# The convolution's seventeenth tap as a float32 product of its own, added in PSUM to x, from the fifth pair on

**Profiler page.** How to read it: one execution, slowest core, us unless ns; L and a number is a source line. 1 busy time by engine, 2 the same in 40 slices (tenths; PEclk the granted TensorE clock), 3 DMA queues, 4 the chain that set the end, 5 groups by cost and what they waited for, 6 DMA issues and landing times.

```text
span 401.1 us, 7115 instructions
## 1 busy us (share of the span) xinstructions
PE 381.1 (95%) x2355; PEld 335.0 (84%) x2355; DVE 354.4 (88%) x743; ACT 270.9 (68%) x541; POOL 192.3 (48%) x363
## 2 busy tenths in 40 slices
PE   7899998999999999999999999999999999999884
PEld 6899876898788888898888988898889988888653
DVE  6889988899979998899979998899979997795795
ACT  2756466677776778767776778768786777757253
POOL 6362044382626636382635627282645726280624
PEclk9999999999999999999999999999999999999998
DMA  8922121120304021220303021303002020000001
GB/s 234 218 35 49 34 50 30 26 54 29 78 27 80 26 48 36 48 58 29 79 28 78 28 38 43 81 0 79 2 28 53 28 53 2 26 0 29 0 28 52
DMA packets 66441, 19.47 MB, mean 49 GB/s; under 512 B 59699, under 2 KB 66246, under 8 KB 66278
## 3 DMA queue, kind: packets, MB, share of 16 engines
q1 hardware_dynamic: 66110, 17.77, 19.0%
q10 hardware_dynamic: 168, 1.12, 0.8%
q0 software_dynamic: 128, 0.13, 0.4%
HBM read 14.82 MB, written 4.19 MB: 47 GB/s over the span
## 4 chain that ended last, share of the span: by engine, by line
DVE 43%; PE 33%; issue 11%; ACT 7%; POOL 3%; DMA 1%; SPq 1%; DVEq 0%; ACTq 0%
PE ps L1473 6%; PE ps L1475 6%; PE ps L1474 6%; PE ps L1681 5%; DVE yc L1115 4%; DVE st L1196 3%; DVE yT L1189 2%; DVE r_t L1187 2%; DVE st L1202 2%; POOL rstd L600 2%; DVE g L1064 2%; DVE r_t L1179 2%; DVE r_t L1182 2%; DVE amask L1158 2%; ACT x L839 2%
## 5 line engine op out<-in xcount | busy, mean ns | idle before, releaser
L1473 PE MATMUL ps<-v_hi,w_hi 128*128 128x256 f32 x272 | 81.1, 298 | 1.7 <-ACT ghn L805 1.0
L1474 PE MATMUL ps<-v_lo,w_hi 128*128 128x256 f32 x272 | 77.6, 285 | 0.0
L1475 PE MATMUL ps<-v_hi,w_lo 128*128 128x256 f32 x272 | 77.4, 285 | 0.0
L647 POOL TENSOR_TENSOR r_t<-xT,r_t 128x512 f32<-128x512 f32 x15 | 19.2, 1279 | 95.9 <-ACT r_t L816 95.9
L1473 PEld LDWEIGHTS ps<-v_hi,w_hi 128*128 128x128 f32 x272 | 51.3, 189 | 5.7 <-DVE v_lo L1087 1.4
L1474 PEld LDWEIGHTS ps<-v_lo,w_hi 128*128 128x128 f32 x272 | 51.4, 189 | 0.3
L1475 PEld LDWEIGHTS ps<-v_hi,w_lo 128*128 128x128 f32 x272 | 51.4, 189 | 0.0
L607 POOL TENSOR_TENSOR late<-x,b_row 128x512 f32<-128x512 f32 x14 | 18.1, 1294 | 36.0 <-DVE v_t L1053 36.0
L613 POOL TENSOR_TENSOR adjT<-adjT,diag 128x512 f32<-128x512 f32 x16 | 20.8, 1300 | 28.7 <-DVE yT L1189 28.5
L1115 DVE SCALAR_TENSOR_TENSOR yc<-m_pm,ls,yc 128x512 f32<-128x512 f32 x48 | 34.1, 751 | 0.0
L600 POOL TENSOR_TENSOR rstd<-var,minus_half 128x4 f32<-128x4 f32 x29 | 33.9, 1168 | 0.0
(11 more groups left out here) (224 smaller groups left out, 1158.0 us busy)
## 6 DMA issues: line engine op xcount, KB each, us to landing
adj_sq<-in_adj_dram SPq DMA_DIRECT2D x64, 128.0 KB, 2.8
out_dram<-late SPq DMA_DIRECT2D x15, 256.0 KB, 2.1
x_in<-in_x_dram SPq DMA_DIRECT2D x48, 64.0 KB, 2.4
late<-in_L_gnn_conv_w_dram ACTq DMA_DIRECT2D x1, 1088.0 KB, 5.6
x_in<-in_x_dram SPq DMA_DIRECT2D x4, 256.0 KB, 5.7
ih_nat<-in_L_gnn_w_ih_dram SPq DMA_DIRECT2D x1, 384.0 KB, 3.8
gin<-in_L_gnn_W_dram SPq DMA_DIRECT2D x2, 128.0 KB, 3.2
out_dram<-late SPq DMA_DIRECT2D x2, 128.0 KB, 2.0
```

What stands on the lines that cost most here:

```text
L1473: pe.matmul(dst, w_hi[:, block_, :], moving_hi, start=start, stop=False)
L1474: pe.matmul(dst, w_hi[:, block_, :], moving_lo, start=False, stop=False)
L1475: return pe.matmul(dst, w_lo[:, block_, :], moving_hi, start=False, stop=stop)
```

**Old kernel.**

- time, median of three: 403.57 us
- profiled execution, own time: 403.19 us
- profiled execution, span: 401.1 us
- TensorE granted clock, mean: 0.996 of full speed
- TensorE busy: 381.1 us (95%)
- VectorE busy: 354.4 us (88%)
- ScalarE busy: 270.9 us (68%)
- GpSimd busy: 192.3 us (48%)
- point products, 272 of each of the three parts: 81.1, 77.6 and 77.4 us
- chain that ended last: VectorE 43%, TensorE 33%, issue 11%, ScalarE 7%

**Task.**

```python
# first layer (GRU-like), per batch
h = relu(bn1(conv1x1(xc)))                    # xc = x transposed: channels x nodes
h = bn2(conv1d(h, conv2_w, 17 taps, pad 8))   # the convolution of this change
x_conv = relu(h + xc)
s = x @ w_se.T + b_se
A = exp(-|s_n - s_m|^2)                       # times mask
x_nmp = A @ relu(x @ w_msg.T + b_msg)
gi = [x_conv, x_nmp] @ w_ih.T + b_ih
gh = x @ w_hh.T + b_hh
r, z = sigmoid(gi_r + gh_r), sigmoid(gi_z + gh_z)
x1 = layernorm(x + (1 - z) * tanh(gi_n + r * gh_n) + z * x)
# second layer
h = (1 + eps) * x1 + adj @ x1
out = layernorm(x1 + relu(h @ W1 + b1) @ W2 + b2)
```

**Change tried.** For the points of quads 2 to 7 the fifth group is left out. The seventeenth tap, scaled by the second batch norm's factor on GpSimd, is turned once on TensorE and copied to SBUF by ScalarE, all in the first pair; it stays float32. For each pair k from the fifth (k = 4) on, ScalarE copies x to the PSUM bank GZ (`seed_x`) at the end of pair k-3, and TensorE adds in pair k-2 one float32 product for each of the two batches (`last_tap`), the first after the turn of the rows and the second after the distances. ScalarE then copies the bank with the shift added into `yc` (`add_shift`), in place of `shift_x`. The gates of pair k-2 that use GZ wait for that copy.

```diff
--- before.py
+++ after.py
@@ -46,6 +46,8 @@
     NATURAL = AHEAD + 1
     SEEDED = 3
     AT_ONCE = 2
+
+    DIRECT = 4
     assert D == P and M == P and HID == 2 * P and TAPS == 17 and PAIRS % 2 == 0 and PAIRS >= 6
 
     ALPHAS = (1.0, 2.0, 0.5)
@@ -124,6 +126,9 @@
         gin1_hi = sb("gin1_hi", [P, HID], F32R)
         gin1_lo = sb("gin1_lo", [P, HID], F32R)
         gin2 = sb("gin2", [P, 2, D])
+
+        tap_nat = msg_nat
+        tap = hh_nat[:, 0, :]
         bn_r = sb("bn_r", [P, 2])
         bn_scale = sb("bn_scale", [P, 2])
         bn_shift = sb("bn_shift", [P, 2])
@@ -281,6 +286,11 @@
         x_hi_ready = sem("x_hi_ready")
         h1_ready = sem("h1_ready")
         xs_ready = sem("xs_ready")
+        tap_scaled = sem("tap_scaled")
+        tap_turned = sem("tap_turned")
+        tap_ready = sem("tap_ready")
+        x_seeded = sem("x_seeded")
+        tap_done = sem("tap_done")
         msg_ready = sem("msg_ready")
         rows_ready = sem("rows_ready")
         msg_seeded = sem("msg_seeded")
@@ -423,6 +433,10 @@
             return 2 <= i < PAIRS - 1
 
 
+        def direct(i):
+            return i + 2 if DIRECT <= i + 2 < PAIRS else None
+
+
         def wait_xT(engine, k):
             if k < NATURAL:
                 engine.wait_ge(xT_ready, k + 1)
@@ -626,6 +640,10 @@
             pool.tensor_scalar(b_rs[:], b_rz[:, 0:1], 0.5, 0.0, ALU.mult, ALU.add)
             pool.tensor_scalar(b_zs[:], b_rz[:, 1:2], -0.5, 0.0, ALU.mult, ALU.add).then_inc(setup_done, 1)
             pool.tensor_tensor(diag[:], ident[:], eps1[:].to_broadcast([P, P]), ALU.mult).then_inc(eps_ready, 1)
+            pool.wait_ge(conv2_loaded, 16)
+            pool.wait_ge(msgse_turned, 1)
+            pool.tensor_tensor(tap_nat[:], conv2_nat[:, :, TAPS - 1], bn_scale[:, 1:2].to_broadcast([P, P]), ALU.mult)\
+                .then_inc(tap_scaled, 1)
 
             for i in range(PAIRS - 1):
                 if i >= 1:
@@ -724,10 +742,21 @@
                 wait_xT(act, k)
                 if k == 0:
                     act.wait_ge(bn_ready, 2)
-                if k >= 4:
-                    act.wait_ge(xc_ready, k - 3)
                 act.activation(yc[(k // 2) % 2][:, k % 2, :], xT[k % T_RING][:], ACT.Identity,
                                bias=bn_shift[:, 1:2]).then_inc(xs_ready, 1)
+
+            def seed_x(k):
+
+                wait_xT(act, k)
+                act.wait_ge(z_tanh, k - 2)
+                act.activation(ps[:, GZ, :], xT[k % T_RING][:], ACT.Copy).then_inc(x_seeded, 1)
+
+            def add_shift(k):
+
+                act.wait_ge(tap_done, k - DIRECT + 1)
+                act.wait_ge(xc_ready, k - 3)
+                act.activation(yc[(k // 2) % 2][:, k % 2, :], ps[:, GZ, :], ACT.Identity, bias=bn_shift[:, 1:2])\
+                    .then_inc(xs_ready, 1)
 
             def seed_messages(k):
 
@@ -923,10 +952,14 @@
                 if i == 0:
                     copy_wave(7)
                     copy_x(head(i))
+                if direct(i) is not None and even:
+                    add_shift(direct(i))
                 if even:
                     copy_minus(q, 2)
                 else:
                     conv_first(i)
+                if direct(i) is not None and not even:
+                    add_shift(direct(i))
                 if i >= 1:
                     ln1_apply(i)
                 if in_parts(i):
@@ -953,12 +986,14 @@
                         v_first(q, 3)
                     xn_first(i)
                 if i == 0:
+                    act.wait_ge(tap_turned, 1)
+                    act.activation(tap, ps[:, DA, 3 * P:4 * P], ACT.Copy).then_inc(tap_ready, 1)
                     copy_wave(10)
                 if i >= 1 and not in_parts(i):
                     agg_first(i)
                 if i >= 2:
                     ln2_apply(i - 2, i)
-                if head(i) is not None:
+                if head(i) is not None and head(i) < DIRECT:
                     shift_x(head(i))
                 if even:
                     conv_first(i)
@@ -982,6 +1017,8 @@
                 update_gate(i)
                 if message(i) is not None:
                     relu_msg(message(i))
+                if i + 1 < PAIRS and direct(i + 1) is not None:
+                    seed_x(direct(i + 1))
 
 
             last = PAIRS - 1
@@ -1478,7 +1515,7 @@
                 return split_product(ps[:, bank, :], GATE[source] + g, moving_hi[:], moving_lo[:], start, stop)
 
             def point(q, v):
-                groups = 4 if v == INF else 5
+                groups = 4 if v == INF or 2 * q >= DIRECT else 5
                 hi = v_hi[:, v, :].rearrange("c (b j) -> c b j", b=4)
                 lo = v_lo[:, v, :].rearrange("c (b j) -> c b j", b=4)
                 dst = ps[:, POINT_BANK[v], 0:HALF].rearrange("c (b j) -> c b j", b=4)
@@ -1592,6 +1629,16 @@
                 pe.matmul(dst, conv1_hi[:], lo, start=False, stop=False)
                 pe.matmul(dst, conv1_lo[:], hi, start=False, stop=True).then_inc(conv1_done, 1)
 
+            def last_tap(k, b):
+
+                pe.wait_ge(tap_ready, 1)
+                pe.wait_ge(x_seeded, k - DIRECT + 1)
+                pe.wait_ge(h1_ready, k + 1)
+                at = (2 * (k % 2) + b) * HP + TAPS - 1
+                return pe.matmul(ps[:, GZ, b * N:(b + 1) * N].rearrange("c (p m) -> c p m", p=2), tap,
+                                 hs[:, at:at + N].rearrange("c (m p) -> c p m", p=2),
+                                 start=False, stop=True, skip_group_check=True)
+
             def messages(k):
                 if k == 0:
                     pe.wait_ge(msgse_ready, 1)
@@ -1656,6 +1703,8 @@
                     pe.wait_ge(w_split, wave_of(GATE[FROM_X]))
                     pe.wait_ge(minus_copied, 2)
                 gate_product(GNH, FROM_X, GATE_N, hi, lo, True, True).then_inc(xgate_done, 1)
+                if i + 1 < PAIRS and direct(i) is not None:
+                    pe.wait_ge(xs_ready, direct(i) + 1)
                 gate_product(GZ, FROM_X, GATE_Z, hi, lo, True, False)
 
             def x_reset_gate(i):
@@ -1809,6 +1858,8 @@
                 ahead = q + 1 if not even and q + 1 < QUADS else None
                 if i >= 1:
                     turn_lr(i)
+                if direct(i) is not None:
+                    last_tap(direct(i), 0)
                 if even:
                     point_plus(q, 1)
                 elif ahead is not None:
@@ -1822,6 +1873,8 @@
                     pe.wait_ge(h1_ready, 3)
                     turn_wave(6)
                 distances(i)
+                if direct(i) is not None:
+                    last_tap(direct(i), 1).then_inc(tap_done, 1)
                 if i == 1:
                     turn_y(i)
                 if head(i) is not None and head(i) < NATURAL:
@@ -1855,6 +1908,8 @@
                 if i == 0:
                     pe.wait_ge(amask_ready, 1)
                     turn_wave(10)
+                    pe.wait_ge(tap_scaled, 1)
+                    pe.transpose(ps[:, DA, 3 * P:4 * P], tap_nat[:], ident[:]).then_inc(tap_turned, 1)
                 if even:
                     point_infinite(q)
                 if i == 0:
```

**Forecast.** TensorE, busy 95% of the span, was taken to bound the kernel in the changed pairs. Balance -2.2, hidden -2, hand-overs +1.3 and set-up +0.5 summed to -2.4 us: 401.2 us, between 398.9 and 404.0.

**Outcome.** New time over old: 0.9960, so close to no change.

The kernel after took 401.82 us (median of six runs, 401.08 to 402.30) beside 403.30 us for the kernel before: ratio 0.9960, 95% interval 0.9950 to 0.9971. It is faster by 1.5 us. In the experiments each time stands beside that of the kernel before on the same chip, so the latter varies a little (403.40 and 403.69 us). The profiled execution took 401.63 us, its span 399.8 us.

A forecast was written before the change was run, and what follows sets the result against it.

The forecast's parts named there:

- Removed: 13.2 us of TensorE time: Quads 2 to 7, six points each: 36 fifth groups of three 256-column products left out, 0.366 us each, 13.2 us in all.
- Added: 24 products at 0.46 us: Twelve pairs gain two float32 products of 256 columns for the tap, 0.46 us each with change of form, 11.0 us.
- A balance of -2.2 us on TensorE: TensorE's removed 13.2 us against its added 11.0 us, counted as a gain of 2.2 us on the engine taken as bound.
- VectorE at 88%: Busy share of VectorE over the span, named as close behind TensorE's 95%; no term of the sum used it.
- About 2 us of the added work hidden: Tap products fall into TensorE's idle time before the turn of y (0.17 us) and an odd pair's neighbour sum (0.31 us).
- The point cut after the sum is gained whole: Odd pairs: the group cut behind the neighbour sum counts in full, while added tap products ahead of it are partly hidden.
- Hand-overs 1.3 us, set-up 0.5 us: Costs: ScalarE's copies of x into PSUM and back, 1.3 us over twelve pairs; tap's scaling, turning, copy at start, 0.5 us.
- The way to the other side: Float32 product costs 0.6 us, or TensorE waits 0.3 us for x each pair: 3.5 us more, 404.7 us; slower 0.17.

**Why the prediction was right, and where its sum was not.**

The forecast was 401.2 us, 2.4 us faster, inside 398.9 to 404.0 us; 401.82 us was measured, 1.5 us faster. The direction and the range held. Below, a group is three float32r products of 256 columns, and the length of a pair is the time from its turn of y (yT to rows, on TensorE) to the next pair's; the neighbour sum is adj @ x1.

**The main cause.** The gain comes from one group in each of six odd pairs, the one that TensorE ran behind the neighbour sum: the steady odd pair went from 22.10 to 21.76 us, and the six together by 2.1 us in the profiled executions. The steady even pair stayed at 23.2 us, because VectorE sets its pace. With that group alone put back the kernel took 404.25 us, slightly more than the 403.69 us of the kernel before on the same chip; with the same number of products put back in the even pairs it took 402.21 us.

**Removed: 13.2 us of TensorE time.** The amount was right, 36 groups at 0.366 us. But its worth was not: with the groups cut and no tap added, the kernel took 402.18 us beside 403.40 us. 1.2 us came of 13.2 (2.1 us in its profiled execution, the fastest of ten).

**Added: 24 products at 0.46 us.** Priced well. In the kernel before, the point that follows the distances starts at 194.44 us and its second product 0.23 us later. In the kernel after, the tap's product starts at 194.66 us and that second product 0.68 us later, so the tap's product cost 0.45 us. Between the turn of the rows and the other point it cost 0.61 us (0.96 us from the turn of the rows to the point's second product, where it was 0.35 us), as TensorE also waited 0.16 us for x to be in PSUM. The Trainium skill, "FP8 and Floating Point Precision" (TensorE Precision Notes), says that true float32 takes four passes through the array; the trace agrees roughly, 0.45 us against 0.122 us for a float32r product of the same size, a factor of 3.7.

**A balance of -2.2 us on TensorE.** This is the step that failed: it took TensorE as the limit of every pair. In the even pairs it and VectorE were level. VectorE was busy for 22.76 of 23.2 us there, before and after. Once TensorE had a little less to do it waited for VectorE instead: 0.3 us for `amask_lo` (the low part of the masked A) and 0.17 us for `xc_lo` (that of the convolution's output) in a steady even pair, and for neither in the same pair of the kernel before. This is shown from both sides. With one of VectorE's sums into `yc` (0.7 us) left out in each of six even pairs the kernel after fell by 2.4 us, to 399.40 us (the steady even pair by 0.33 us), and the kernel before not measurably (403.23 beside 403.40 us). The prediction named VectorE at 88% as close behind, from the average over the span, and drew nothing from it; by pair it reads 98% in the even pairs and 87% in the odd ones.

**About 2 us of the added work hidden.** Right as a mechanism, and stronger than said. In the odd pair both halves of the tap vanished in the waits for `yT` and for the normalised x: from the turn of y to the neighbour sum the odd pair takes 5.73 us before, after, and with the groups cut and no tap. The weight loads' waits for `yT` fell from 3.9 to 2.5 us between 100 and 370 us. Hiding was not a bonus on top of the balance, though: what TensorE does ahead of the neighbour sum in an odd pair is worthless to cut and, up to the idle time there, free to add.

**"The point cut after the sum is gained whole."** Right: 0.34 us gained of 0.366 us. Taken by itself, six times 0.366 us is 2.2 us, and it was the only term that brought anything.

**Hand-overs 1.3 us, set-up 0.5 us.** The hand-overs cost nothing that the odd pair's length shows: 21.76 us with them, 21.73 us with the groups cut and no tap. ScalarE's copy back fell into its wait for the normalisation, which shrank from 1.27 to 0.69 us. The start was dearer than the forecast: 0.44 us up to the turn of y in pair 2 (the third), and 0.40 us in pair 2 itself, which gets a tap while none of its groups is cut. TensorE reached its neighbour sum 7.54 us behind the turn of y there, where it was 7.13 us before.

**Why 1.5 and not 2.4 us.** Cut at each turn of y, the two profiled executions differ by +0.44 us in the start and pair 1, -2.1 us in the six odd pairs from pair 3 to 13, +0.40 us in pair 2, +0.10 us in pairs 4 and 6, and -0.1 us in the rest: -1.3 us, as the spans do. Pair 4 was 0.43 us longer and pair 6 0.33 us shorter, as GpSimd's addition ran into VectorE's sum in pair 4 of the kernel after and in pair 6 of the kernel before (below). It did so in pair 2 of the kernel after as well, but that pair is as long without it: with the group behind the sum put back in the odd pairs, the profiled execution had no such collision there and pair 2 took the same 23.62 us. So the forecast's near miss is in part luck: its balance on TensorE, -2.2 us, has nearly the size of what the six odd pairs gave for another reason, and its terms for hiding, hand-overs and set-up nearly cancel.

**The way to the other side** (a product at 0.6 us, or a wait of 0.3 us for x in each pair that is passed on) did not happen: the product cost 0.45 us, and the wait of 0.16 us for x was not passed on in the odd pair. Without the cut the added work does show: the tap with all groups kept took 410.38 us, 7.0 us more than before.

**What to carry to other kernels.**

When two engines stand near 90% over the span, cut the loop into its pieces (here odd and even pairs) and read both engines' busy time in each; here a saving on TensorE counted only in the pieces where VectorE had slack, and only behind the wait for x. Two parts of a change that move work on the same engine can't be summed from their separate runs: the cut alone gave -1.2 us, the tap alone +7.0 us, and both together -1.5 us.

TensorE's busy share did not show its new waits: in the even pair of the kernel after it read 23.22 of 23.23 us while the engine started nothing for 0.3 and 0.17 us longer than its work needed, as the record of a 512-column product (0.39 us) is longer than the distance to the next start (0.23 us). The distance between starts shows it. The Trainium skill, "Perfetto Trace Analysis" (Identifying the Most-Contended Engine), says that the busy share of matmuls is not a good measure of how close a kernel is to the roofline, because pipelined instructions look smaller in the trace. This trace agrees that the share misleads, but here the records look longer than their distance, 0.39 us against 0.23 us.

**What was not expected of the hardware.**

VectorE's last pair of sums into `yc` in an even pair takes 1.40 us, but 1.7 to 1.9 us in one or two even pairs of seven of the eight profiled executions, ten pairs in all. Where VectorE sets the pace, the pair is then 23.6 instead of 23.2 us long. In each of the ten it began while GpSimd's addition of b2 was running. GpSimd and VectorE in pair 2 of the kernel after, then in pair 6, where the addition was over (181.10 + 1.30 us = 182.40):

```profile
90.87 1.29 POOL L621 TENSOR_TENSOR late<-x,b_row 128x512 f32<-128x512 f32 x1
91.56 1.81 DVE L1152 SCALAR_TENSOR_TENSOR yc<-m_pm,ls,yc 128x512 f32<-128x512 f32 x2
```

```profile
181.10 1.30 POOL L621 TENSOR_TENSOR late<-x,b_row 128x512 f32<-128x512 f32 x1
182.36 1.40 DVE L1152 SCALAR_TENSOR_TENSOR yc<-m_pm,ls,yc 128x512 f32<-128x512 f32 x2
```

Overlaps of 0.60 and 0.67 us (pairs 2 and 4 after) and 0.51 us (pair 6 before) went with 0.41, 0.48 and 0.32 us more: each time the overlap less 0.19 us. It is so to 0.01 us in all ten, and overlaps of 0.19 or 0.20 us in five other pairs went with 0.01 us more. The kernel with the groups cut and no tap had two such pairs among its seven even ones. The Trainium skill, "SBUF — State Buffer" (Who interferes with whom), says that VectorE and GpSimd share one port pair and that this is "an exclusive lock"; the trace agrees that the later instruction is held and not merely slowed, but for the 0.19 us.

GpSimd comes late in these pairs behind a small instruction of its own, which took long. In all ten it took 2.74 or 2.75 us, while VectorE ran through `amask_lo` and the instructions behind it, and in no other even pair more than 1.12 us. Pair 4 of the kernel after, then pair 6:

```profile
131.72 2.74 POOL L591 TENSOR_TENSOR lr<-msg_pre,lr 128x12 fp32r<-128x12 f32 x1
```

```profile
177.07 0.61 POOL L591 TENSOR_TENSOR lr<-msg_pre,lr 128x12 fp32r<-128x12 f32 x1
```

What decides in which pairs this happens is open, and no run moved either instruction. As a collision is worth 0.3 to 0.5 us in the pairs that VectorE paces, it is a likely source of the spread of the runs (401.12 to 402.90 us with the groups cut and no tap), but this was not shown.
